# Paired-expert passes: five pieces of VectorE's work one unit later in its order

### Which function is being tuned?

```python
def _L2_ffn_ref(hidden_states, gate_w, w_gate, w_up, w_down, ws_gate, ws_up, ws_down):
    x = hidden_states.reshape(-1, h)
    logits = jnp.einsum('th,eh->te', x, gate_w)              # 16 experts
    scores = jax.nn.softmax(logits, axis=-1)
    topk_w, topk_idx = jax.lax.top_k(scores, 2)
    combine = jnp.zeros((T, E)).at[jnp.arange(T)[:, None], topk_idx].add(topk_w)
    g = jnp.einsum('th,ehi->tei', x, w_gate)                 # I = 64 per expert
    u = jnp.einsum('th,ehi->tei', x, w_up)
    act = jax.nn.silu(g) * u
    routed = jnp.einsum('tei,eih,te->th', act, w_down, combine)
    sg = jax.nn.silu(x @ ws_gate) * (x @ ws_up)              # shared, 128 wide
    return routed + sg @ ws_down

x = x + 0.5 * _L2_ffn_ref(_layernorm(x), ...)
```

### Which lines change?

In VectorE's order the centring moves from the end of unit 1 to the end of unit 2, the update of x from unit 0 to unit 1, the inverse root's steps from units 4 and 5 to units 5 and 6, the normalisation from unit 6 to unit 7, and the choice's steps start in unit 2 instead of 1 and must be done by the end of unit 7 instead of 6. ScalarE's square, its copy of the normalised columns and its tanh of the choice, and GpSimd's remainder of the columns, move with them. TensorE's order stays as it is.

```diff
@@ ScalarE
-                        if norm_more and u == at_mean:
+                        if norm_more and u == at_mean + 1:
                             norm.square(ac, T + ahead)
-                        if norm_more and u == at_spread:
+                        if norm_more and u == at_spread + 1:
                             columns_high(T + ahead, p if deep else 1 - p)
@@ VectorE
-                        if norm_more and u == at_var + 1:
-                            root, root_count = norm.root(dv, T + ahead), per_slot(INVERSE_ROOT_STEPS + 1, u, at_spread)
-                        if more and u == at_logits + 1:
-                            choice, choice_count = choose(T + 1), per_slot(steps + 4, u, at_turn)
+                        if norm_more and u == at_var + 2:
+                            root, root_count = norm.root(dv, T + ahead), per_slot(INVERSE_ROOT_STEPS + 1, u, at_spread + 1)
+                        if more and u == at_logits + 2:
+                            choice, choice_count = choose(T + 1), per_slot(steps + 4, u, at_turn + 1)
                         hidden(T, u, p, root, root_count, choice, choice_count)
-                        if u == at_spread - 1:
+                        if u == at_spread:
                             advance(root, INVERSE_ROOT_STEPS + 1)
-                        if u == at_turn - 1:
+                        if u == at_turn:
                             advance(choice, steps + 4)
                         if u == moe.at_update and not (first and p == 0):
                             update(T - 1, tile(t - 1))
-                        if norm_more and u == at_mean:
+                        if norm_more and u == at_mean + 1:
                             norm.centre(dv, T + ahead, tile(t + ahead))
-                        if norm_more and u == at_spread:
+                        if norm_more and u == at_spread + 1:
                             normalise(T + ahead, True)
@@ paired_experts
-                        at=(1, 3, 6, 0, 7), margin_after=3, at_update=0, lead=[2] + [3] * 7, buffers=6, deep=True)
+                        at=(1, 3, 6, 0, 7), margin_after=4, at_update=1, lead=[2] + [3] * 7, buffers=6, deep=True)
```

### What does the profiler show before the change?

How to read it: one execution, slowest core, us unless ns; L and a number is a source line. 1 busy time by engine, 2 the same in 40 slices (tenths; PEclk the granted TensorE clock), 3 DMA queues, 4 the chain that set the end, 5 groups by cost and what they waited for, 6 DMA issues and landing times. The chain is left out here.

```text
span 6125.1 us, 74431 instructions
## 1 busy us (share of the span) xinstructions
PE 4781.2 (78%) x20988; PEld 3410.2 (56%) x20988; DVE 3540.1 (58%) x8801; ACT 2486.6 (41%) x4920; POOL 1971.4 (32%) x2378
## 2 busy tenths in 40 slices
PE   6688888777998778897878787778687877778783
PEld 3266666533876555675545454445455666556562
DVE  6633333367774555675656666656566665545673
ACT  4533333256875556784333322323334430111342
POOL 0011111113343324432633312213365345144434
PEclk9855655588999889998989877879898986666796
DMA  8280000001870000682000000000002740000474
GB/s 360 74 269 1 0 0 0 1 7 62 257 231 16 14 11 18 212 260 76 18 6 0 1 0 0 0 0 0 4 18 90 235 139 22 0 19 10 153 222 131
DMA packets 274339, 449.89 MB, mean 73 GB/s; under 512 B 27376, under 2 KB 221936, under 8 KB 256032
## 3 DMA queue, kind: packets, MB, share of 16 engines
q1 hardware_dynamic: 241248, 379.03, 18.8%
q0 software_dynamic: 32768, 67.17, 3.6%
HBM read 307.66 MB, written 176.18 MB: 79 GB/s over the span
## 5 line engine op out<-in xcount | busy, mean ns | idle before, releaser
L283 POOL DMA_INDIRECT dispatched<-rows,slots x512 | 511.0, 998 | 540.8 <-DVE block_table L459 236.9
L2657 POOL TENSOR_TENSOR p_keep<-p_z,p_hist 128x32 f32<-128x32 f32 x256 | 64.9, 253 | 1017.1 <-ACT p_z L2616 1017.1
L2389 POOL TENSOR_TENSOR p_keys<-p_k,k_others 128x512 f32<-128x512 f32 x128 | 142.0, 1147 | 448.1 <-ACT p_k L2331 448.1
L290 POOL DMA_INDIRECT rows<-expert_out,slots x256 | 250.8, 980 | 102.1 <-issue 44.5
L2533 PEld LDWEIGHTS bank<-p_hist,k_others 128*128 128x128 f32 x512 | 127.6, 290 | 271.9 <-DVE p_hist L2703 233.9
L2533 PE MATMUL bank<-p_hist,k_others 128*128 128x32 f32 x512 | 137.5, 360 | 165.3 <-DVE p_hist L2703 164.1
L96 PE MATMUL bank<-x_sb,k_first 128*128 (+1 forms) x224 | 161.8, 812 | 121.0 <-PEq L2752 67.4
L2691 DVE SCALAR_TENSOR_TENSOR p_rh<-bank,k_others,p_r 128x32 f32<-128x32 f32 x256 | 63.6, 248 | 289.2 <-ACT p_r L2613 157.1
L2290 PEld LDWEIGHTS bank<-p_turned,p_vals 128*128 128x128 f32 x1024 | 165.4, 249 | 63.4 <-ACT p_turned L2342 37.8
L2613 ACT ACTIVATE p_r<-bank,b_r 128x32 f32<-128x32 f32 x256 | 73.1, 285 | 292.5 <-PE bank L2533 292.5
L2290 PE MATMUL bank<-p_turned,p_vals 128*128 128x64 f32 x1024 | 168.2, 334 | 12.6 <-ACT p_turned L2342 11.7
(11 more groups left out here) (1283 smaller groups left out, 15261.7 us busy)
## 6 DMA issues: line engine op xcount, KB each, us to landing
p2e_wbuf<-weights SPq DMA_DIRECT2D x46, 1026.5 KB, 5.6
p3e_wbuf<-weights SPq DMA_DIRECT2D x46, 1026.5 KB, 5.5
expert_out<-turned_out SPq DMA_DIRECT2D x184, 256.0 KB
dispatched<-m_w_high SPq DMA_DIRECT2D x36, 1024.0 KB, 27.4
p6e_wbuf<-weights SPq DMA_DIRECT2D x46, 768.0 KB, 4.5
p7e_wbuf<-weights SPq DMA_DIRECT2D x46, 768.0 KB, 4.6
p2e_xin<-dispatched SPq DMA_DIRECT2D x46, 256.0 KB, 5.7
p3e_xin<-dispatched SPq DMA_DIRECT2D x46, 256.0 KB
```

The lines of the kernel that those rows point to most:

```text
L283: pool.indirect_dma_start(out=self.disp, out_offset=bass.IndirectOffsetOnAxis(ap=self.slots[:, g, at:at + 1], axis=0), in_=self.rows[:, g ...
L290: pool.indirect_dma_start(out=out, out_offset=None, in_=self.ybuf, in_offset=bass.IndirectOffsetOnAxis(ap=self.slots[:, g, at:at + 1], axi ...
L2389: pool.tensor_tensor(keys[n % 4][:, :, :], one, w["head_keys"][:, :, :], ALU.mult)\
```

### What were the times without the change?

| | before |
|---|---|
| median of 3 runs | 6132.53 us (6125.94 to 6135.09) |
| profiled execution | 6126.91 us, span 6125.1 us |
| TensorE matmul busy | 4781.2 us (78%) |
| VectorE busy | 3540.1 us (58%) |
| ScalarE busy | 2486.6 us (41%) |
| GpSimd busy | 1971.4 us (32%) |
| mean granted TensorE clock | 0.808 of full speed |

### What was predicted before the run?

The prediction found neither engine full in the four paired-expert passes and bounded the gain by TensorE's 6.3 us wait per tile. Taking 5 us, 4 x 6 x 5 = 120 us, it forecast 6010 us, range 5965 to 6085.

### What happened to the run time?

Change in run time: -2.3%.

| | before | after |
|---|---|---|
| median of 4 runs | 6131.01 us (6125.94 to 6135.09) | 5988.33 us (5973.07 to 6005.43) |
| ratio | | 0.9768, 95% interval 0.974 to 0.9797 |
| profiled execution | 6126.91 us, span 6125.1 us | 6005.43 us, span 6002.9 us |
| four passes, first to last silu | 1002.2 us | 854.6 us |

The kernel is 142.7 us faster by the medians. In the profiled executions the four passes alone are 147.6 us shorter.

What follows compares the result with a forecast made beforehand.

Steps and rivals of the forecast that it cites:

- VectorE's three waits: Paired-expert passes, per tile: VectorE waits 3.8 us ahead of the normalisation, 1.9 the centring, 1.8 the update, 7.5 in all.
- The new waits: Inverse root ahead of the spread, x ahead of the first down product: fall where TensorE would wait for a multiply anyway.
- The way to a slower kernel: Update holds first down product, normalisation holds ScalarE's next silu: 1.4 us in each of 32 tiles, 6177 us; slower 0.06.
- the gain of a tile: Four paired-expert passes, six of eight tiles each: 5 us per tile, at most TensorE's 6.3 us wait; 120 us in all.

### Why was the prediction right, and what it left out?

The main cause is TensorE's waiting. Before the change VectorE stood, in its fixed order, ahead of three operations that need a result of the TensorE step just under way, and the multiply that frees the next gate bank stood behind them; so TensorE waited 137.5 us for VectorE in the four passes. With each of the three one unit later it waited 39.8 us. That is 97.7 us of the 147.6 us by which the passes became shorter (1002.2 to 854.6 us). Another 49.2 us is TensorE's busy time for the same matmuls, 861.3 us before and 812.1 us after. Together they make 146.9 us. The prediction, 6010 us for the measured 5988.33 us, had the first part as its mechanism and not the second.

- **Each of the three operations carries a part of the gain.** The pieces were put back one at a time, the choice of the experts together with the centring, to which it was tied. The passes grew by 27.7 us with the update of x back, by 53.1 us with root and normalisation back, and by 66.2 us with centring and choice back: 147.0 us in sum, against the 147.6 us gained. That the two meet so closely is partly luck: the three runs bring back 110.6 us of waits where 97.7 us had gone, and 35.6 us of busy time where 49.2 us had gone, and by the ratios of the whole times they come to about 127 us of 142.7 us.
- **The time follows TensorE's waits and busy time, not the length of VectorE's waits.** VectorE's longest wait was the normalisation's, 3.8 us per tile; with it and the root back the passes took 53.1 us more. The centring's was 1.9 us per tile and cost more, 66.2 us with the choice back too, 70.9 us when the choice stood in its old place in both kernels. In all kernels measured, TensorE's waits for VectorE and its busy time fill the passes but for 2.7 to 4.9 us.
- **The moved choice brought nothing.** It was moved with the rest, and put back alone it left the passes at 849.9 us against 854.6 us, which by the whole time (0.9753 and 0.9768 of the time before) is no difference.
- **What was said of VectorE's three waits held.** The prediction let the normalisation's wait go nearly whole, the update's mostly, and about 1 us of the centring's stay. The normalisation's wait went from 3.8 to 0.6 us per tile, the update's from 1.8 to 0.5, the centring's from 1.9 to 0.4 in the first pass, and to 1.4 (8.4/6) in the second.
- **The new waits were harmless, as forecast.** TensorE's first down product did not wait for x although the update stands behind two more multiplies. It did so, for 30.6 and 30.7 us in four passes, only in the two kernels with the choice back, where six steps of the choice stood ahead of the update too. The way to a slower kernel that the prediction named, the update holding the first down product, thus exists, but through the choice's steps and not through the two multiplies; and with the choice alone back that wait left the passes no longer than without it.
- **The term mis-sized was the gain of a tile.** "The gain cannot exceed TensorE's 6.3 us per tile; I take 5", times 24, gave 120 us; the passes gained 147.6 us, 6.15 us for each of 24 tiles, and the kernel 142.7 us. The wait alone gave less than 5, 97.7/24 = 4.1 us; TensorE's busy time gave 49.2/24 = 2.0 us, which the prediction did not have. So two errors went against each other, and that 120 us came near is partly luck. The 6.3 us was the wait of the weight load, which runs beside earlier matmuls; in the same stretch TensorE's matmuls stood still 4.7 us per tile (33.1/7). The gain stayed below 6.3 us but not below 4.7 us: TensorE's standing still is no upper bound, because with the waits busy time went too.
- **The clock.** Before the change TensorE stood still 2.28 us in step 4, with other waits earlier in the tile, and then the matmuls of a unit started 0.43 us apart instead of 0.23 us. The granted clock of that stretch (2981.92 to 2985.60 us) was 0.55, mostly the lower of the clock's two levels, 1.2 instead of 2.4 GHz; from 2976.00 to 2979.50 us, ahead of the wait, it was 1.00. Over whole passes it was 0.95 to 0.96 before and 0.98 to 1.00 after. When the wait was filled with eight products that nothing reads, the kernel before had a clock of 0.98 to 0.99 and its passes were 24.4 us shorter. The Trainium skill, "TensorE: Matmul & The Clock Gate", section "What's actually happening", says that the clock is set by how busy TensorE has been lately; the trace agrees, with 0.55 behind the wait and 1.00 in the same place (2985.15 to 2988.00 us) where the wait was filled. The fall is no property of one wait: with root and normalisation back alone the clock stayed at 0.99 to 1.00, and with the update back it was 0.97 to 0.98. What combination of waits brings it about was not settled.
- **Not all of the 49.2 us is the clock.** In the timelines of the four passes 172 of about 2520 recorded matmuls of 512 columns took 0.55 us or more before and 54 after. At 0.43 instead of 0.23 us each, the 118 that are gone make 24 us, an estimate. An estimate for most of the rest: matmuls that follow one another start 0.23 us apart and last 0.39 us, so that they overlap in the record, while the last ahead of a wait counts whole and the first behind it lasts 0.50 us. Each interruption thus adds about 0.27 us, and the stretches of unbroken matmul work fell from 125 to 41 in the four passes, 23 us. With the centring and the choice back TensorE was busy 15.6 us longer than after the change at a clock of 0.99 to 1.00, which the clock does not explain.

### What carries over to other kernels?

Where two engines work through fixed orders on shared buffers, look for an operation that waits for the other engine's step now under way, and see what stands behind it: if it is the work that frees the other engine's buffer, put that work first, by moving the waiting operation one unit later. Size the gain by the time that the bounding engine stands still behind the wait (for TensorE the wait of its matmuls, not of its weight loads), and add the busy time that goes with the wait, of which the clock is a part; the length of the other engine's waits ranked the pieces wrongly here. A piece that is moved along for the sake of order need not bring anything, as the choice here: put it back alone to see.

### What did the runs show of the hardware?

VectorE's busy time in the passes rose from 638.8 to 670.1 us with the same 409 instructions in each. A few small steps became longer. The largest rise in the first pass is in a step of the choice; in the second pass that step kept its 218 ns. In the first pass, before and after (busy us, mean ns):

```profile
L1159 DVE TENSOR_TENSOR p4a_c<-p4a_mk,k_others 128x64 f32<-128x64 f32 x7 | 1.5, 218 | 0.0
```

```profile
L1159 DVE TENSOR_TENSOR p4a_c<-p4a_mk,k_others 128x64 f32<-128x64 f32 x7 | 8.1, 1155 | 0.0
```

Where the step is long, it ends when an operation of GpSimd ends that ran beside it (first GpSimd's, then VectorE's):

```profile
2983.85 1.29 POOL L1116 TENSOR_TENSOR p4a_low<-p4a_hid,p4a_high 128x512 fp32r<-128x512 f32 x1
```

```profile
2983.64 1.58 DVE L1159 TENSOR_TENSOR p4a_c<-p4a_mk,k_others 128x64 f32<-128x64 f32 x1
```

GpSimd's subtraction ends at 2985.14 us, the small step at 2985.22 us. The multiplies by the weight, which read one operand from PSUM, keep their mean of 679 ns. The Trainium skill, "SBUF — State Buffer", section "SBUF: two separate sides", says that a VectorE operation with two SBUF inputs and a GpSimd operation that reads SBUF exclude each other for a whole instruction; the trace agrees in that the step ends with GpSimd's. In the record VectorE's step starts 0.21 us ahead of GpSimd's, which took its usual time (1.29 us, the mean of that pass), so which of the two took hold first the trace does not show. The root's first step, with one SBUF input, rose too, in the first pass from 314 to 718 ns; whether from the same cause the runs do not show. No single move is to blame: with the choice alone back VectorE was busy 641.0 us, with the choice moved but the root and the normalisation back 623.5 us, less than before the change. Which small steps fall beside GpSimd's subtractions depends on the whole order.
